# Small products over all 32 rows of a slot, with the work of a chunk in another order

## The diff under test

Two things. First, each small product takes all 32 rows of its slot as the contracted dimension. The rows without a token have to be zero for that: the two copies of ScalarE that fill `tx` (the inverses) and `tat` are scaled per partition by a new input `token`, 1 in rows with a token and 0 in the others. Second, the first loop's order is changed on TensorE, ScalarE and VectorE, with the rings in the same order: `mean` goes ahead of the last backward heads, mix 2 ahead of the decay's product, the values' projection ahead of mix 4; on VectorE `centre` moves from the middle of an iteration to the end of the one before it, one `backward_heads` moves behind `factor_end`, and the other pieces stand between other pivot steps (`update`, `reciprocals`). The diff, with VectorE's middle part and the rings left out:

```diff
+        token_s = sb("token_s", [128, 1])
...
             def slots_of(f):
...
-                return [(TP * b2 + row, count) for b2 in range(2) for row, _, count in BLOCKS
-                        if (f < NC if row == 0 else f >= DELAY)]
...
+                return [TP * b2 + row for b2 in range(2) for row in (0, SLOT) if (f < NC if row == 0 else f >= DELAY)]
...
             def inverse(f, part):
...
-                    for row, count in slots_of(f):
-                        last = mm(o[row:row + N2, n // 24, col:col + N2], gm_v[row:row + count, 0, :, n],
-                                  gm_v[row:row + count, 1, :, n], at_tile=(row, row))
+                    for row in slots_of(f):
+                        last = mm(o[row:row + N2, n // 24, col:col + N2], gm_v[row:row + SLOT, 0, :, n],
+                                  gm_v[row:row + SLOT, 1, :, n], at_tile=(row, row))
...
-                            last = mm(o[row:row + SLOT, m // 12, col:col + T_X], tx[row:row + N1, n, T_X:TW],
-                                      av[row:row + N1, f % 2, :, n], at_tile=(row, row))
+                            last = mm(o[row:row + SLOT, m // 12, col:col + T_X], tx[row:row + SLOT, n, T_X:TW],
+                                      av[row:row + SLOT, f % 2, :, n], at_tile=(row, row))
...
-                                          tx[row:row + N2, n, T_X:TW], wv2[row:row + N2, f % 2, n, :], at_tile=(row, row))
+                                          tx[row:row + SLOT, n, T_X:TW], wv2[row:row + SLOT, f % 2, n, :], at_tile=(row, row))
...
-                                      av[row:row + N1, f % 2, 0:N2, n], tx[row:row + N1, n, 0:SW], at_tile=(row, row + SLOT))
+                                      av[row:row + SLOT, f % 2, 0:N2, n], tx[row:row + SLOT, n, 0:SW], at_tile=(row, row + SLOT))
...
-                                          tat[row:row + N2, f % 2, n, :], pv[row:row + N2, n, :], at_tile=(row, TP * b2))
+                                          tat[row:row + SLOT, f % 2, n, :], pv[row:row + SLOT, n, :], at_tile=(row, TP * b2))
...
                 if c3 is not None:
                     heads(c3, "fwd", 2)
                     heads(c3, "bwd", 0)
-                    heads(c3, "bwd", 1)
                     key_norms(c3, 0)
                     key_norms(c3, 1)
+                    heads(c3, "bwd", 1)
+                if c1 is not None:
+                    mean(c1, 0)
+                    mean(c1, 1)
+                if c3 is not None:
                     heads(c3, "bwd", 2)
                 if c2 is not None:
-                    for half in range(2):
-                        mix(c2, 0, half)
-                    for half in range(2):
-                        mix(c2, 1, half)
+                    for n in range(2):
+                        mix(c2, n, 0)
+                        mix(c2, n, 1)
                 if f is not None:
                     for part in range(6):
                         inverse(f, part)
                 if c1 is not None:
-                    mean(c1, 0)
-                    mean(c1, 1)
                     var(c1)
                 if c2 is not None:
+                    mix(c2, 2, 0)
+                    mix(c2, 2, 1)
                     decay_in(c2, 0)
                     decay_in(c2, 1)
                 if f is not None:
                     first_products(f, 0, 0, 1)
                 if c2 is not None:
-                    for half in range(2):
-                        mix(c2, 2, half)
-                    for half in range(2):
-                        project(c2, "k", half)
-                    for half in range(2):
-                        decay_out(c2, half)
+                    project(c2, "k", 0)
+                    project(c2, "k", 1)
+                    decay_out(c2, 0)
+                    decay_out(c2, 1)
                 if f is not None:
                     first_products(f, 1, 0, 1)
                     second_products(f, 0, 0, 1)
                 if c2 is not None:
-                    for half in range(2):
-                        project(c2, "r", half)
-                    for half in range(2):
-                        mix(c2, 3, half)
+                    project(c2, "r", 0)
+                    project(c2, "r", 1)
+                    mix(c2, 3, 0)
+                    mix(c2, 3, 1)
                 if f is not None:
                     second_products(f, 1, 0, 1)
                     second_products(f, 2, 0, 1)
                 if c2 is not None:
-                    for half in range(2):
-                        project(c2, "g", half)
+                    project(c2, "g", 0)
+                    project(c2, "g", 1)
+                if c3 is not None:
+                    project_v(c3)
+                if f is not None:
+                    apply_a(f, 0)
                 if c2 is not None:
                     mix(c2, 4, 0)
                     mix(c2, 4, 1)
                 if f is not None:
-                    apply_a(f, 0)
                     apply_a(f, 1)
                 if c3 is not None:
-                    heads(c3, "gram", 0)
-                    project_v(c3)
-                    heads(c3, "gram", 1)
-                    heads(c3, "gram", 2)
+                    for d in range(3):
+                        heads(c3, "gram", d)
...
-                nc.scalar.copy(tx[:, :, T_X:T_X + N2].rearrange("p (l n) j -> p l n j", l=2),
-                               hpair(key)[:, :, 0:24 * N2].rearrange("p l (n j) -> p l n j", j=N2)).then_inc(x_ready, 1)
+                a(tx[:, :, T_X:T_X + N2].rearrange("p (l n) j -> p l n j", l=2),
+                  hpair(key)[:, :, 0:24 * N2].rearrange("p l (n j) -> p l n j", j=N2), ACT.Copy, scale=token_s[:, :]
+                  ).then_inc(x_ready, 1)
...
-                nc.scalar.copy(tat[:, f % 2, 16 * j:16 * (j + 1), 0:N1].rearrange("p (b n) i -> p b n i", b=2),
-                               hpair(key)[:, :, 0:8 * SW].rearrange("p b (n j) -> p b n j", j=SW)[:, :, :, T_X:SW]
-                               ).then_inc(tat_ready, 1)
+                a(tat[:, f % 2, 16 * j:16 * (j + 1), 0:N1].rearrange("p (b n) i -> p b n i", b=2),
+                  hpair(key)[:, :, 0:8 * SW].rearrange("p b (n j) -> p b n j", j=SW)[:, :, :, T_X:SW], ACT.Copy,
+                  scale=token_s[:, :]).then_inc(tat_ready, 1)
...
                     first_products(f, 0)
                 if c2 is not None:
                     copy_k(c2)
+                    decay_exp(c2)
                 if f is not None:
                     first_products(f, 1)
-                if c2 is not None:
-                    decay_exp(c2)
-                if f is not None:
                     cross_products(f, 0)
                 if c2 is not None:
                     copy_r(c2)
...
                     decay_factors(c2, 1)
                 if f is not None:
                     cross_products(f, 1)
+                if c2 is not None:
+                    gate_tanh(c2)
+                if f is not None:
                     cross_products(f, 2)
                 if c2 is not None:
-                    gate_tanh(c2)
                     decayed_parities(c2, 0)
+                if c3 is not None:
+                    copy_v(c3)
                 if f is not None:
                     copy_y(f, 0)
                     copy_y(f, 1)
...
                     decay_factors(c2, 3)
                 if c3 is not None:
                     similarities(c3, 0)
-                    copy_v(c3)
                     similarities(c3, 1)
                     similarities(c3, 2)
                 if c2 is not None:
...
             embedded(0)
             prepare_weights()
+            centre(0)
             for i in range(NC + 2):
                 c1, c2, c3 = iteration(i)
                 f, g = solve_of(i), factor_of(i)
+                n1, _, n3 = iteration(i + 1) if i + 1 < NC + 2 else (None, None, None)
                 if g is not None:
                     factor_start(g)
                     pivots(g, 18, 18)
...
                 if g is not None:
...
+                if c1 is not None:
+                    normalised(c1)
+                if c2 is not None:
+                    decayed(c2, 2)
+                    decayed(c2, 3)
+                if g is not None:
+                    update(g, 3)
+                    reciprocals(g, 2)
+                if c1 is not None:
+                    difference(c1)
+                if c3 is not None:
+                    bound(c3)
+                if g is not None:
+                    update(g, 2)
                 if n1 is not None:
                     embedded(n1)
                 if g is not None:
-                    update(g, 3)
-                    reciprocals(g, 2)
+                    reciprocals(g, 1)
                 if n3 is not None:
                     backward_heads(n3, 0)
-                if g is not None:
-                    update(g, 2)
-                    reciprocals(g, 1)
-                if n3 is not None:
```

(82 more changed lines are left out.)

## The program it belongs to

```python
xxx = x + dxprev * time_maa_x                  # dxprev: mean of the neighbouring tokens less x
m = tanh(xxx @ maa_w1)                         # five mixes, and from them r, k, v, g and the decay w
cs = cumsum(-exp(w))
A = tril(r*exp(cs_f) @ (k*exp(-cs_f)).T) + triu(r*exp(-cs_b) @ (k*exp(cs_b)).T, 1)
kn = k / max(norm(k), 1e-12)
P = eye(T) + exp(clip(temp * (kn @ kn.T), -20, 20))
y = A @ solve(P, v)                            # per image and head
h = h + normalised(y) * silu(g) @ Wo
h = h + gelu(layernorm(h) @ W0.T + b0) @ W1.T + b1
```

## Baseline

| | before |
|---|---|
| time, median of 3 | 970.7 us (967.07 to 974.93) |
| the profiled execution | 978.22 us, span 976.4 us |
| TensorE matmul busy | 757.3 us (78%), 14,002 matmuls |
| VectorE busy | 627.3 us (64%) |
| ScalarE busy | 345.7 us (35%) |
| mean granted clock of TensorE | 0.767 of full speed |
| chain that ended last, by engine | PE 60%, DVE 22%, issue 10%, ACT 7% |

### Profiler output for the unedited kernel

The page is one execution under the profiler, slowest core; times in us unless marked ns, Lnnn a source line. Parts: engine busy times, 40 slices in busy tenths (PEclk is TensorE's granted clock), DMA queues, the critical chain, the costliest instruction groups (busy, mean ns, idle before and its releaser), DMA issues.

```text
span 976.4 us, 31470 instructions
## 1 busy us (share of the span) xinstructions
PE 757.3 (78%) x14002; PEld 550.6 (56%) x14002; DVE 627.3 (64%) x1742; ACT 345.7 (35%) x625; POOL 39.8 (4%) x43
## 2 busy tenths in 40 slices
PE   3887967699689698687779658279458989989888
PEld 2454635476466366455557447258146667667666
DVE  7366598978968948957786695546762764742210
ACT  1345735246236225233622622211412232323322
POOL 7000000000000000000000000000000000000000
PEclk9898978778679668867756755555666897989979
DMA  5112100201101101100110410100210111200100
GB/s 159 64 48 84 57 38 14 82 3 56 40 2 57 40 4 56 52 3 3 57 41 3 114 41 16 64 3 3 75 31 4 62 33 31 85 30 22 38 10 19
DMA packets 13871, 40.05 MB, mean 41 GB/s; under 512 B 2261, under 2 KB 5471, under 8 KB 13736
## 3 DMA queue, kind: packets, MB, share of 16 engines
q1 hardware_dynamic: 13736, 38.05, 12.1%
HBM read 23.49 MB, written 14.55 MB: 39 GB/s over the span
## 4 chain that ended last, share of the span: by engine, by line
PE 60%; DVE 22%; issue 10%; ACT 7%; DVEq 0%; ACTq 0%
PE bank L530 42%; PE bank L531 19%; DVE suo L1573 3%; DVE suo L1581 3%; DVE prod L1445 2%; DVE gm L1608 1%; DVE at L1537 1%; DVE xs L1464 1%; ACT L1286 1%; DVE din_m L1625 1%; DVE rdiag L1566 1%; DVE suo L1601 1%; ACT din_m L1107 1%; DVE xc L1408 1%; DVE wv L1627 1%
## 5 line engine op out<-in xcount | busy, mean ns | idle before, releaser
L1573 DVE SCALAR_TENSOR_TENSOR suo<-suo,rdiag 128x342 f32<-128x342 f32 (+5 forms) x360 | 132.2, 408 | 0.5
L1581 DVE TENSOR_TENSOR suo<-suo 128x342 f32<-128x342 f32 (+5 forms) x360 | 107.8, 339 | 0.0
L531 PE MATMUL bank<-gm 18*19 18x19 f32 (+1 forms) x3072 | 48.0, 205 | 73.5 <-DVE gm L1608 26.3
L530 PE MATMUL bank<-xs,wproj_s 128*96 128x296 f32 x192 | 79.6, 579 | 22.4 <-DVE xs L1464 21.2
L531 PEld LDWEIGHTS bank<-gm 19*19 19x19 f32 (+1 forms) x3072 | 45.4, 134 | 79.3 <-issue 49.0
L530 PEld LDWEIGHTS bank<-xs,wproj_s 128*96 128x96 f32 x192 | 43.3, 235 | 53.2 <-DVE xs L1464 24.5
L531 PE MATMUL bank<-tx,av 18*19 18x53 f32 x1536 | 68.4, 251 | 1.4 <-ACT tat L1143 1.0
L531 PE MATMUL bank<-av,tx 18*32 18x35 f32 x1536 | 59.9, 240 | 5.9 <-issue 4.8
L530 PE MATMUL bank<-pat,wtok_s 128*96 128x288 f32 x192 | 52.7, 435 | 12.9 <-DVE bank L1363 12.4
L1445 DVE SCALAR_TENSOR_TENSOR prod<-bank,chan_s,dx 96x296 f32<-96x296 f32 x80 | 38.1, 516 | 37.9 <-PE bank L530 37.8
L531 PEld LDWEIGHTS bank<-av,tx 18*32 18x32 f32 x1536 | 53.6, 130 | 13.8 <-issue 12.6
(11 more groups left out here) (182 smaller groups left out, 1330.8 us busy)
## 6 DMA issues: line engine op xcount, KB each, us to landing
at_spill<-at SPq DMA_DIRECT2D x8, 888.0 KB, 4.5
atc<-at_spill SPq DMA_DIRECT2D x8, 888.0 KB, 5.4
pat<-in_patches SPq DMA_DIRECT2D x8, 864.0 KB, 5.1
h_spill<-hbuf SPq DMA_DIRECT2D x8, 222.0 KB, 3.6
gate_spill<-th SPq DMA_DIRECT2D x8, 222.0 KB, 3.2
y_spill<-yT SPq DMA_DIRECT2D x8, 222.0 KB, 2.3
yin<-y_spill SPq DMA_DIRECT2D x8, 222.0 KB, 2.8
gin<-gate_spill SPq DMA_DIRECT2D x8, 222.0 KB, 3.1
```

Of the source, the lines that this page charges most:

```text
L530: return nc.tensor.matmul(o, l, r, start=start, stop=stop)
L531: return nc.tensor.matmul(o, l, r, start=start, stop=stop, tile_position=at_tile)
L1573: stt(out=o_m[:, l, 0:N2 * k].rearrange("p (c i) -> p c i", i=k), in0=s_m[:, l, N2 + k, 0:k].unsqueeze(1).broadcast_to([128, N2, k]), scal ...
L1581: tt(rest, rest, o_m[:, l, 0:N2 * k].rearrange("p (c i) -> p c i", i=k), ALU.subtract).then_inc(fstep, 1)
```

## On the chip

The kernel now needs 1.4% less time.

| | before | after |
|---|---|---|
| time, median | 971.93 us (967.07 to 974.93, 4 runs) | 957.62 us (955.92 to 959.31, 4 runs) |
| ratio | 1 | 0.9857, 95% interval 0.981 to 0.9905 |
| span of the profiled execution | 976.4 us | 954.5 us |
| matmul busy in it | 757.3 us | 741.2 us |
| VectorE busy in it | 627.3 us | 629.2 us |

The account below looks back on a forecast made before the run. The prediction took TensorE to bound the kernel where the change acts; 35 us from the clock of the small products and 18 us from waits made 53 us, 970.7 - 53 = 918 us, range 865 to 962 us.

Parts of the forecast that it names:

- the first term of the sum: Small products on TensorE: full slots move about 3,500 of 9,216 from clock 0.50 to the higher clock, 35 us saved.
- The price: Small products on TensorE: 10 ns saved for each one moved to the higher clock, from 25.8 and 15.8 ns.
- The second term: TensorE's waits for factor, centred tokens and mixes, 37.5 us, go with the new order; half counted, 18 us.
- The way to the slower side: TensorE's clock stays at 0.50, VectorE delays the factor some 2 us in eight iterations: 987 us; slower by over 1%, 0.08.

## Review

### Why the forecast direction was right and its size wrong

The forecast was 918 us, 53 us less, with a range of 865 to 962 us; measured were 957.62 us, some 14 us less. **The main cause of the gain is the early mean**: with it alone the kernel takes 0.9761 of the time before (954.51 against 976.73 us, 22 us less). It takes away the hop in which TensorE stood still while VectorE centred and ScalarE squared: 16.7 us of waits for that square in the first loop are gone. The other moves made beside it give some 6 to 14 us back (0.9901 for the whole order against 0.9761 with 18 or 19 rows, 955.85 against 949.66 us with full rows), and the full rows alone give nothing that can be measured (0.9989, interval 0.9958 to 1.0019).

The step that failed is the first term of the sum: "part of the small products go to the higher clock: at 10 ns each, and about 3,500 of the 9,216 of them", 35 us. With the full rows alone the kernel took 974.63 against 976.73 us; by the interval of the ratio no more than 0.4%, some 4 us, can have come of it.

- The clock rose little. In the first loop, from the first unit factor to the seventh (GpSimd's copies that mark VectorE's factors), the mean clock was 0.78 with the full rows alone against 0.76, and the matmuls on tiles of the array were busy 144.69 against 149.71 us: 5 us, in one profiled execution each. In one solve of the second loop, whose order the change does not touch, the mean clock over 1,306 matmuls was 0.57 before and 0.57 after, busy 50.86 and 50.97 us. That the small products ran at 0.50 while TensorE was busy 8.90 of 10 us was read rightly; that the empty rows of the slots were the reason was a guess. In the second loop 216 products of 32 rows run at 0.50 with TensorE never idle, in 3.83 us, and with 18 and 19 rows in 3.84 us.
- The price was one for all kinds. The inverses, a third of the products, take 11.3 ns each at 1.00 and 11.2 ns at 0.50, so a higher clock is worth nothing to them; first products would gain 7.4 ns (17.9 to 10.5), second products of 53 columns 20 ns (43.4 to 23.3). The 10 ns were read from two stretches with different products in them, 25.8 and 15.8 ns, and so mixed the kind of product with the clock.

The second term, half of three waits of TensorE, for the factor, the centred tokens and the mixes (14.5 + 12.2 + 10.8 = 37.5 us), 18 us, was nearer: the order alone took about 1% off, some 8 to 10 us. But the forecast treated the order as one thing. It is a move that gains 22 us and a set of moves that gives back part of it. Of the three waits 31.5 us are gone, while new ones came (10.9 us for the centring, `xc`, and 13.6 us for ScalarE's similarities where 6.9 us were before), so the count by halves came out near by luck more than by reading.

That full rows cost no time of their own was right: one inverse takes 206 ns in the mean after and 205 ns before. The Trainium skill's page "TensorE: Matmul & The Clock Gate", section "Why this matters for your kernels", has it that a single product over 32 rows takes as long as one over 128; the two means agree for 18, 19 and 32 rows, and no run here has the same product over 128. That the scale is off the path was right too: it adds 3.5 us to ScalarE, and the kernel with rows and scale alone is not slower.

The way to the slower side named the right half of it (the clock stays at 0.50) and the wrong other half: VectorE's centring at the end of an iteration does not delay the factor, it belongs to the move that pays. In the changed kernel the first solves' unit factors follow each other in 65.9 and 67.4 us where they took 68.8 and 71.0 us.

Still open: whether the full rows give half a per cent in the new order (0.9857 and 0.9844 with them, 0.9901 without, intervals that touch), and which of the other moves costs the time: the traces point at the values' projection and copy ahead of the three gram products, behind which TensorE stands still for 2.8 us and the next embedding takes 8.1 to 8.8 instead of 6.1 us, but no run made these two alone.

### What to carry to other kernels

A bundle of moves is priced move by move: look for the hop over two engines after which the bounding engine stands still with its next instruction waiting, and take that one first; each other move has to show a wait of its own, or it only shifts where the queue stands. A new wait of the bounding engine can cost more than its own length: here 2.8 us of standing still were followed by a fall of the clock from 1.00 to 0.50 and some 2 us more in the embedding behind it. Before a higher clock is put into a sum, read the pace of the same kind of product at both clocks: a product that comes every 11 ns at either has nothing to gain.

### What the runs showed of the hardware that was not expected

- Small products over tiles of the array run on at half clock although the engine is never idle, with 32 rows (216 products in 3.83 us, busy 3.83 us, clock 0.50) or with 18 and 19 (the same products in 3.84 us, clock 0.50). In the changed kernel TensorE had no gap from 505 to 519 us, large matmuls and small products, and the clock was 0.50 all the way.
- The inverses, 19 columns with all four slots at work, come every 11.2 to 11.3 ns at both clocks.
- With the full rows alone the mean clock of the whole run was 0.779 against 0.767 in the profiled executions, and the time was the same within its interval: a mean clock is not a measure of time.
- The same embedding of 24 matmuls took 5.99 us at 1.00 and 8.24 us at a mean clock of 0.73, with a gap of TensorE of 0.61 and of 2.83 us ahead of the 32 products before it.
